# Attention and expert kernel: start-up and side work reordered, mask counts moved to ScalarE, mask rows copied by GpSimd

## The diff under test

ScalarE stores the key chunks 0 and 1 before it counts the first mask, and makes `any_row` itself by scaling; VectorE turns the counts into `any_key` by a comparison with 1500. VectorE copies the turned tokens and makes the queries before it converts the first mask. GpSimd's first mask copy waits for the first weighed queries. PE runs the interleaved projections two ahead and one a chunk, with no doubled ones, and spreads the second `any_row` after chunk 13. The mask rows of the second batch's pairs 4 to 7 are copied by GpSimd behind the weighing of the queries, not by DMA. ScalarE scales 6 weights after later units, VectorE the other 3, two of them behind divide(1).

```diff
@@ -53,8 +53,8 @@
 RSQRT_SEED = float(0x5f375a86 - 0x40000000 - 0x00400000)
 EPS = 1e-5
 LO_BY_POOL = (1, 3, 5)
-SCALE_AFTER = (3, 5, 7, 9, 11, 13, 15)
-BESIDE_TWICE = (0, 7, 8, 9)
+SCALE_AFTER = (4, 6, 8, 11, 13, 15)
+BESIDE_AHEAD = 2
 NPROB = 3
 NDOWN = 4
 LAG = 3
@@ -88,7 +88,7 @@
     spread = (row[:, None] == den[None]).astype(np.float32)
     skip = np.insert(np.eye(S, dtype=np.float32), QSPLIT, 0.0, axis=0)
     row_mask = np.zeros((P, S), np.float32)
-    row_mask[MROW:ROWS] = NK * skip
+    row_mask[MROW:ROWS] = skip
     halves = np.zeros((P, 2, S), np.float16)
     for h in range(2):
 
@@ -281,9 +281,6 @@
                     sp.dma_start(keys[r:MROW:NTERM, 1, :, 0:NK], k_pair[:, 1, part, :]).then_inc(k1_placed, 16)
 
             load_weights(2)
-            sp.wait_ge(s["mask1_made"], 1)
-            sp.dma_start(keys[MROW:P, 1, HP:PAIRS, 0:NK],
-                         keys[MROW:P, 1, 0:1, 0:NK].to_broadcast([MPAD, HP, NK])).then_inc(s["mask1_rest"], 16)
             sp.dma_start(pick_down[:, :, :], d["pick_down"]).then_inc(s["picks_loaded"], 16)
             for e in range(3, NE):
                 if e >= STAGED:
@@ -304,8 +301,6 @@
                 nc.scalar.activation(k_pair[:, 0, 0, chunk(c)], k0_bank[c][:, 0:width(c)], ACT.Identity,
                                      bias=k_bias).then_inc(s["k_hi_made"], 1)
 
-            act.wait_ge(s["first_loaded"], 16)
-            store_k0_hi(0)
             def store_v(b, c):
                 act.wait_ge(s["v_made"], NCH * b + c + 1)
                 act.wait_ge(s["v_set"], 2)
@@ -327,6 +322,13 @@
                 nc.scalar.activation(keys[MROW:ROWS, b, p, 0:NK], keys[MROW:ROWS, b, 0, 0:NK], ACT.Copy,
                                      accum_out=masked[MROW:ROWS, b:b + 1]).then_inc(s["mask_counted"], 1)
 
+            def make_any_row(b):
+
+                act.wait_ge(s["mask_counted"], b + 1)
+                act.wait_ge(s["early_loaded"], 16)
+                nc.scalar.activation(any_row[MROW:ROWS, b, :], row_mask[MROW:ROWS, :], ACT.Copy,
+                                     scale=masked[MROW:ROWS, b:b + 1]).then_inc(s["any_row_done"], 1)
+
             def scale_weights(e):
                 act.wait_ge(w_loaded[e % STAGED], 16 * (e // STAGED + 1))
                 w = w_raw[:, e % STAGED, :, :].rearrange("p m n -> p (m n)")
@@ -339,8 +341,11 @@
                                          ring[MROW * side:MROW * (side + 1), f, 0:2 * T].rearrange("r (p t) -> r p t", p=2),
                                          ACT.Copy).then_inc(s["queries_stored"], 1)
 
+            act.wait_ge(s["first_loaded"], 16)
+            store_k0_hi(0)
+            store_k0_hi(1)
             count_masked(0, HP - 1)
-            store_k0_hi(1)
+            make_any_row(0)
             store_queries(0)
             store_queries(1)
             store_k0_hi(2)
@@ -349,7 +354,8 @@
             for c in range(NCH):
                 store_k1(c)
             count_masked(1, 1)
-            for c in range(NCH):
+            make_any_row(1)
+            for c in range(NCH - 1):
                 store_v(1, c)
             nc.scalar.activation(tanh_g[:, :], gates[0:T, :], ACT.Tanh).then_inc(s["gates_tanh"], 1)
 
@@ -362,6 +368,7 @@
                     misc[ONEROW:ONEROW + 1, 0:UW], ACT.Copy).then_inc(s["max_copied"], 1)
 
             copy_max(0)
+            store_v(1, NCH - 1)
             for u in range(2 * B * UNITS):
                 if u % UNITS == UNITS - 1 and u + 1 < 2 * B * UNITS:
                     copy_max(u // UNITS + 1)
@@ -443,6 +450,7 @@
             pe.wait_ge(s["early_loaded"], 16)
             pe.wait_ge(s["ln_done"], 1)
             nc.tensor.transpose(st[:, 0, 0, 0:T], xn[:, :], ident[0:T, 0:T]).then_inc(s["ln_turned"], 1)
+            keep_clock(5)
             pe.wait_ge(s["ln_copied"], 1)
             nc.tensor.matmul(st[:, 0, 1, 0:T], w_q, xnT[:, :], start=True, stop=True).then_inc(s["q_made"], 1)
             pe.wait_ge(ctx0_loaded[1], 16)
@@ -462,8 +470,8 @@
             make_k(0, 2, k0_bank[2])
             pe.wait_ge(s["ctx_pad_set"], 1)
             pe.wait_ge(s["wv_loaded"], 16)
+            make_v(0, 0)
             spread_any(0)
-            make_v(0, 0)
 
             def score_chunk(g):
                 b, m = divmod(g, CHUNKS)
@@ -474,7 +482,7 @@
                 if m == HALF_CHUNKS:
                     pe.wait_ge(s["qrs_made"], b + 1)
                     if b:
-                        pe.wait_ge(s["mask1_rest"], 16)
+                        pe.wait_ge(s["mask1_rest"], 2)
                     else:
                         pe.wait_ge(s["mask0_rest"], 2)
                 if g < HALF_CHUNKS and p == 0:
@@ -514,6 +522,8 @@
                 if u == 0:
                     pe.wait_ge(s["key_pad_set"], 1)
                     pe.wait_ge(s["k1_stored"], 3)
+                    pe.wait_ge(s["v_stored"], NCH + 1)
+                if u == 1:
                     pe.wait_ge(s["v_stored"], NCH * B)
                 if u >= 2:
                     pe.wait_ge(s["exps_done"], u - 1)
@@ -586,17 +596,16 @@
                         pe.wait_ge(s["k1_stored"], 1)
                     make_v(1, c, (i % 2,))
 
-            i = 0
+            for i in range(BESIDE_AHEAD):
+                beside(i)
             for g in range(HALF_CHUNKS + 2):
                 score_chunk(g)
-                while i < min(g + 1 + sum(at <= g for at in BESIDE_TWICE), 2 * (2 * NCH + 2)):
-                    beside(i)
-                    i += 1
-                if g == HALF_CHUNKS - 1:
+                beside(g + BESIDE_AHEAD)
+                if g == HALF_CHUNKS:
                     turn_max(0)
-                    spread_any(1)
-            pe.wait_ge(s["v_stored"], NCH * B)
-            keep_clock(4, st[:, 1, 1, :])
+            pe.wait_ge(s["any_done"], 1)
+            keep_clock(4, pv)
+            spread_any(1)
             g = HALF_CHUNKS + 2
             for u in range(2 * B * UNITS):
                 score_tiles(u)
@@ -698,21 +707,12 @@
             dve.wait_ge(s["x_loaded"], 16)
             layer_norm(s["ln_step"]).then_inc(s["ln_done"], 1)
 
-            def make_any_row(b):
-
-                dve.wait_ge(s["mask_counted"], b + 1)
-                nc.vector.tensor_scalar(any_row[MROW:ROWS, b, :], row_mask[MROW:ROWS, :], masked[MROW:ROWS, b:b + 1],
-                                        None, ALU.is_gt).then_inc(s["any_row_done"], 1)
-
             def make_any(b):
                 dve.wait_ge(s["any_spread"], b + 1)
                 nc.vector.scalar_tensor_tensor(out=any_key[:, b, :, :],
-                                               in0=pv[:, 0:S].unsqueeze(1).to_broadcast([P, 2, S]), scalar=1.0,
-                                               in1=halves, op0=ALU.min, op1=ALU.mult).then_inc(s["any_done"], 1)
-
-            dve.wait_ge(mask_loaded[0], 16)
-            nc.vector.tensor_scalar(keys[MROW:P, 0, 0, 0:NK], mask_raw[MROW:P, 0, :], 0.0, None,
-                                    ALU.is_equal).then_inc(s["mask0_made"], 1)
+                                               in0=pv[:, 0:S].unsqueeze(1).to_broadcast([P, 2, S]),
+                                               scalar=float(NK), in1=halves, op0=ALU.is_lt, op1=ALU.mult).then_inc(s["any_done"], 1)
+
             dve.wait_ge(s["ln_turned"], 1)
             nc.vector.tensor_copy(xnT[:, :], st[:, 0, 0, 0:T]).then_inc(s["ln_copied"], 1)
 
@@ -732,12 +732,14 @@
             dve.wait_ge(s["q_hi_done"], 1)
             nc.vector.tensor_tensor(q_pair[:, 1, :], q_raw[:, :], q_pair[:, 0, :],
                                     ALU.subtract).then_inc(s["q_lo_done"], 1)
+            dve.wait_ge(mask_loaded[0], 16)
+            nc.vector.tensor_scalar(keys[MROW:P, 0, 0, 0:NK], mask_raw[MROW:P, 0, :], 0.0, None,
+                                    ALU.is_equal).then_inc(s["mask0_made"], 1)
+            store_k0_lo(1)
             dve.wait_ge(s["mask0_made"], 1)
             nc.vector.tensor_copy(keys[MROW:ROWS, 0, 1:HP - 1, 0:NK],
                                   keys[MROW:ROWS, 0, 0:1, 0:NK].to_broadcast([NR, HP - 2, NK]))\
                 .then_inc(s["mask0_spread"], 1)
-            make_any_row(0)
-            store_k0_lo(1)
             make_any(0)
 
             def weigh_queries(b, p0, p1, done):
@@ -795,9 +797,7 @@
                     dve.wait_ge(mask_loaded[1], 16)
                     nc.vector.tensor_scalar(keys[MROW:P, 1, 0, 0:NK], mask_raw[MROW:P, 1, :], 0.0, None,
                                             ALU.is_equal).then_inc(s["mask1_made"], 1)
-                if g == HALF_CHUNKS - 2:
-                    make_any_row(1)
-                if g == HALF_CHUNKS:
+                if g == HALF_CHUNKS + 1:
                     make_any(1)
                 if g in (2 * HALF_CHUNKS + 6, 3 * HALF_CHUNKS + 6):
                     sum_heads(g // HALF_CHUNKS - 2)
@@ -808,15 +808,14 @@
 
             scale_weights(len(SCALE_AFTER))
             divide(0)
-            scale_weights(len(SCALE_AFTER) + 1)
```

(10 more changed lines are left out.)

## What the kernel has to compute

```python
def kernel_math(x, ctx, mask, g_xattn, g_ffn, ...):      # x 16x56x128, ctx 16x1500x128, mask 16x56x1500
    h = layernorm(x)
    q, k, v = h @ qw.T + qb, ctx @ kw.T + kb, ctx @ vw.T + vb      # 16 heads of 8
    s = einsum("bhqd,bhkd->bhqk", q * 8 ** -0.5, k)
    s = where(mask[:, None] == 0, -1e9, s)
    x = x + tanh(g_xattn[0]) * (softmax(s) @ v @ ow.T + ob)
    f = layernorm(x)                                     # 896 tokens
    w = top2_normalised(sigmoid(f @ gate_w + bias))      # 8 experts
    ffn = 0.1 * shared_expert(f) + sum_e(0.1 * w_e * expert_e(f))  # 128 -> 512 -> 128, exact gelu
    return x + tanh(g_ffn[0]) * ffn / (max|ffn| + 1e-6)
```

## Baseline

| | |
|---|---|
| median of 3 runs | 96.33 us (96.01 to 96.38) |
| the profiled execution | 96.47 us |
| its span, slowest core | 94.6 us (cores 91.9 to 94.6) |
| mean granted TensorE clock of the cores | 0.925 (slowest core) to 0.995 |
| busy: PE / DVE / ACT / POOL | 83% / 74% / 59% / 55% |
| L761, reading a chunk's maximum, x48 | 31.3 us, mean 677 ns |
| L796, the second mask's conversion | 1.1 us |
| L935 and L955, two pairs of mask rows copied by GpSimd | 2683 and 2682 ns each |
| L285, four pairs of mask rows copied by DMA | 750 KB, 14.6 us to landing |
| GpSimd idle before its first weight (L975) | 5.6 us |

### Profiler output for the unedited kernel

The page is one execution under the profiler, slowest core; times in us unless marked ns, Lnnn a source line. Parts: engine busy times, 40 slices in busy tenths (PEclk is TensorE's granted clock), DMA queues, the critical chain, the costliest instruction groups (busy, mean ns, idle before and its releaser), DMA issues.

```text
span 94.6 us, 2601 instructions; the slowest of 8 cores (91.9 to 94.6 us)
## 1 busy us (share of the span) xinstructions
PE 78.4 (83%) x1062; PEld 59.6 (63%) x1062; DVE 69.6 (74%) x151; ACT 56.1 (59%) x101; POOL 52.3 (55%) x45
## 2 busy tenths in 40 slices
PE   5950789997954988999999999985997789999930
PEld 5830657974942654666666666764776779888720
DVE  4533895899695689888998899796415868897870
ACT  5102656559971235799989998982790039995000
POOL 7412821956991470079999999999980000435000
PEclk9998557999996558999999999999999999999998
DMA  1799966799999999991635554300000000000000
GB/s 44 121 267 275 341 141 173 130 233 280 337 229 202 203 220 194 182 171 62 234 123 144 203 216 93 133 7 0 7 0 0 0 7 0 0 7 0 0 0 24
DMA packets 5492, 11.84 MB, mean 125 GB/s; under 512 B 609, under 2 KB 2881, under 8 KB 5482
## 3 DMA queue, kind: packets, MB, share of 16 engines
q1 hardware_dynamic: 5338, 11.62, 49.7%
q10 hardware_dynamic: 144, 0.07, 0.3%
HBM read 7.79 MB, written 0.06 MB: 83 GB/s over the span
## 4 chain that ended last, share of the span: by engine, by line
PE 58%; DVE 18%; DMA 12%; SPq 5%; issue 3%; ACT 0%; DVEq 0%
PE ring L492 12%; PE pv L543 12%; PE st L523 11%; DMA mask_raw<-in_mask 7%; PE st L642 6%; DMA keys<-k_pair 5%; PE ring L659 4%; SPq L266 3%; DVE max_part L761 3%; DVE any_row L704 2%; PE st L416 2%; PE pv L659 2%; PE misc L659 2%; PE misc L504 2%; DVE q_pair L731 1%
## 5 line engine op out<-in xcount | busy, mean ns | idle before, releaser
L761 DVE TENSOR_REDUCE max_part<-ring 112x1 f32<-112x512 f32 (+1 forms) x48 | 31.3, 677 | 6.1 <-PE ring L492 5.9
L371 ACT ACTIVATE probs<-st 128x896 f32<-128x896 f32 x24 | 21.8, 914 | 9.0 <-PE st L523 8.8
L492 PE MATMUL ring<-keys,qrs 121*112 121x512 f16 (+1 forms) x48 | 19.9, 428 | 1.3 <-DMA keys<-k_pair 0.7
L977 POOL TENSOR_TENSOR w_pair<-w_raw,w_pair 128x1024 f16<-128x1024 f32 x9 | 19.2, 2136 | 0.7
L543 PE MATMUL pv<-probs,v_ext 128*32 128x112 f32 (+1 forms) x384 | 14.2, 265 | 1.4 <-DVE sums L778 1.4
L523 PEld LDWEIGHTS st<-qrs,keys 121*128 121x128 f16 x192 | 12.4, 105 | 3.1 <-issue 1.1
L523 PE MATMUL st<-qrs,keys 121*128 121x112 f16 x192 | 14.3, 220 | 0.0
L975 POOL CAST w_pair<-w_raw 128x1024 f16<-128x1024 f32 x9 | 10.3, 1141 | 5.7 <-ACT w_raw L333 5.6
L543 PEld LDWEIGHTS pv<-probs,v_ext 128*32 128x32 f32 (+1 forms) x384 | 8.6, 109 | 5.2 <-issue 3.1
L981 POOL TENSOR_TENSOR hid_pair<-hid,hid_pair 128x448 f16<-128x448 f32 x3 | 3.4, 1148 | 12.4 <-DVE hid_pair L880 12.4
L492 PEld LDWEIGHTS ring<-keys,qrs 121*112 121x112 f16 x48 | 6.5, 137 | 6.0 <-DVE max_part L761 2.3
(11 more groups left out here) (129 smaller groups left out, 112.3 us busy)
## 6 DMA issues: line engine op xcount, KB each, us to landing
w_raw<-in_w SPq DMA_DIRECT2D x9, 512.0 KB, 4.6
keys<-k_pair SPq DMA_DIRECT2D x4, 375.0 KB, 7.9
keys<-k_pair SPq DMA_DIRECT2D x8, 128.0 KB, 3.0
mask_raw<-in_mask SPq DMA_DIRECT2D x2, 375.0 KB, 6.0
ctx_in<-in_ctx SPq DMA_DIRECT2D x1, 750.0 KB, 8.7
keys<-keys SPq DMA_DIRECT2D x1, 750.0 KB, 14.6
ctx_in<-in_ctx SPq DMA_DIRECT2D x2, 256.0 KB, 5.4
keys<-k_pair SPq DMA_DIRECT2D x4, 119.0 KB, 5.0
```

The source lines that it names most:

```text
L371: nc.scalar.activation(probs[:, u % NPROB, :, :], st[:, u % 2, :, 0:UW], ACT.Exp).then_inc(s["exps_done"], 1)
L492: nc.tensor.matmul(ring[0:QW, g % 2, 0:width(c)], qrs[0:ROWS, b, p, :, :].rearrange("r h q -> r (h q)"), keys[0:ROWS, b, p, chunk(c)], sta ...
L761: nc.vector.tensor_reduce(max_part[:, b * PAIRS + p, c:c + 1], ring[0:QW, g % 2, 0:width(c)], AX.X, ALU.max).then_inc(s["max_read"], 1)
L977: nc.gpsimd.tensor_tensor(w_pair[:, e, :, 1, :], w, w_pair[:, e, :, 0, :], ALU.subtract).then_inc(s["w_split"], 1)
```

## Expected

Start-up and twelve chunks, paced by VectorE's 0.68 us maxima, delay all behind them, a PE-bound stretch and the experts. 2 (start-up) + 3 (chunks) - 0.7 (keys) + 0.9 (tail) + 0.5 (clock) = 5.7 us: 96.33 to 90.6, range 88.6 to 92.9.

## Timing with the edit

The edit saved 4.1% of the run time.

The changed kernel took 93.33 us (median of 4 runs, 91.99 to 93.96) against 96.23 us in the same session: the ratio is 0.9587, 95% interval 0.9506 to 0.9668, so 3.2 to 4.8 us faster. The ratio leaves out two of the four runs (93.94 and 93.96), in which the cores of one die were granted a lower clock than those of the other; by it the time is 96.33 x 0.9587 = 92.4 us.

A forecast was written before the change was run, and what follows sets the result against it.

The forecast's parts named there:

- the side: Whole kernel: faster, slower or within 0.5% of the kernel before; chances 0.94 faster, 0.03 within 0.5%, 0.03 slower.
- The chunks: Twelve chunks up to unit 0: PE keeps up with VectorE's 0.68 us a maximum, 9.3 us against 12.4, about 3 off.
- The held step: Second batch's any_row among the twelve chunks: 2.00 us on VectorE, ending with GpSimd's copy; on ScalarE it leaves VectorE's queue.
- Start-up: Before the first chunk: turned tokens and query path go ahead of the mask conversion, queries weighed 2 us earlier, not 2.6.
- keys that DMA brings hardly earlier: Landings of the keys, set against the earlier work: 0.7 us of the gain taken back.
- The keys of the second batch: Part of the counter-case: with GpSimd's weight splits they come late enough to give back all of the head start.
- Tail: After the units: the 2.27 us scale that held the head sums moves behind divide(1), 1.2 us off, less 0.3.
- the two scales ahead of divide(2): VectorE's tail: 0.3 us taken off the gain for them; in the counter-case they hold the projection 2 us.
- Clock: Low-clock stretch in which unit 0 took 0.95 us: less idling of PE spares part of it, 0.5 us.
- The strongest way to the other side: Second batch's keys and GpSimd's weight splits late, two scales holding the projection 2 us: 97.0 us; slower had chance 0.03.

## Looking back

### Why the prediction was right on the side and too low on the time

The prediction was 90.6 us, in a range of 88.6 to 92.9. By the ratio to the kernel before (0.9587) the time is 92.4 us, inside it; the plain median of four runs, 93.33, is above it. The gain was 4.0 us, not 5.7.

**Main cause.** VectorE no longer makes `any_row` of the second batch, the small step (57x56 elements) between the count of a query's masked keys and its spreading over the partitions. Of the 4.2 us by which the median core reached its last operation sooner, 3.0 lie in the twelve chunks ahead of the first unit (12.94 to 9.95 us), most of them behind chunk 8, where this step stood: from chunk 8 to the merged maxima it was 5.75 us before and 3.88 after. Before, on six of eight cores VectorE was held in the step until GpSimd's copy of mask rows ended, 1.29 to 2.70 us in all. With this step alone moved to ScalarE in the old kernel this part fell to 3.97 us, and the twelve chunks to 10.78, by 2.2.

**The rest of the twelve chunks.** The first eight took 6.53 us instead of 7.19. Their end is set by a transfer: chunk 8 started 0.04 us behind the landing of the third part of the keys on seven of eight cores before and six of eight after. These keys landed 1.4 us earlier (23.46 to 22.11), the first chunk came 0.45 earlier. The earlier landing goes with the new order of the start-up, for with the first mask converted first again they landed at 23.41.

**The even spacing of the value and key projections** is not shown as a cause of its own. Put alone into the old kernel it left the part from chunk 8 on at 6.11 us and cost 5 us in all (101.57 us): its first pieces held up the first chunk, its last ones ScalarE's copy of the maxima, and on seven of eight cores PE then ran at half clock at the first units; the core that kept full clock had a span only 1.2 us above the median of the old kernel. With the old, doubled spacing put back in the changed kernel the twelve chunks took 11.66 us, 1.7 more, but six of eight cores were granted 0.50 to 0.66 of the clock in the first of them; the two at full clock took 10.96 and 11.04, against 9.90 for the changed kernel's cores at full clock. So the spacing is worth about 1.1 us where the other parts are in place, and helps to keep the clock.

**The chunks.** The forecast was 3 us less, 2.00 us of a step that ends with GpSimd's copy and the rest by PE keeping up with VectorE: twelve reads of 0.68 us and a mask conversion, 9.3 us. The size was right (3.0), in part by luck. The held step was right. But VectorE's reads do not bound the first eight chunks, as the wait for the third keys does, and the second mask's conversion, taken as 1.1 us, took 1.69 (median), beside GpSimd's subtraction of keys.

**Start-up: the step that failed.** The prediction counted 2 us for the weighed queries, let them all reach the first chunk, and took back only 0.7 us for keys that DMA brings hardly earlier. The queries came 2.1 us earlier; the first chunk came only 0.45 us earlier, so that late keys cost 1.6 us. It needs the first keys, whose last transfer landed at 15.42 us before and at 15.49 after; on six of eight cores the first chunk started 0.13 to 0.14 us behind it. Their four transfers stand behind loads issued before them. With the 750 KB load of the second context issued behind them, they landed at 12.66 us, and the first chunk started at 14.20 us instead of 15.93. The twelve chunks then took 2.4 us more, as the third keys landed 1.2 us later: an earlier first chunk brings nothing when chunk 8 waits for a landing that comes no earlier. The Trainium skill, in "DMA: Bandwidth & Descriptors", section "Two DMAs through the same engine are not ordered", says that descriptors within one queue of an engine start in order, but are pipelined. This run fits that, with those 1.7 us; it does not tell whether the order held the keys back or a shared rate. On the slowest core the keys landed at 16.86 us, so that its first chunk started later than before (17.00 against 16.63 us), and it was granted 0.58 of the clock over its first chunks.

**The keys of the second batch** were feared to come late enough to take back more. On seven of eight cores hardly anything was lost for them; core 6 lost 1.2 us. That GpSimd and no longer DMA copies the mask rows is part of why: with these rows brought by DMA again the unit stretch took 28.19 us, 1.3 more, and on all eight cores that batch's first chunk started 0.20 us behind the last transfer of its keys, which took 9.45 us to land instead of 8.32; on one core PE stood idle 1.97 us. The old kernel with only `any_row` moved met the same wait on six cores and kept 0.6 of its 2.2 us.

**Tail.** 1.2 less 0.3 us were forecast. The way from the last copy of maxima to the attention result became 1.1 us shorter, but the layer norm behind it 0.36 longer, as GpSimd's last split now reaches into it: 0.7 us net. The price of the two scales ahead of divide(2) that was feared did not show as such. With the old order put back the first part was 0.75 us longer and the second 0.36 shorter.

**Clock.** 0.5 us were forecast, from less low clock at the first units. The units did become 0.4 us shorter, but not by that on most cores: six of eight were granted full clock there before too. On three cores at full clock the second exponential started 2.10 us behind the first before, on three after 1.76 to 1.77, which makes up most of it. Against that stand 0.4 us more between the merged maxima and unit 0, which were not forecast. The slowest core did gain at its units (28.19 to 26.84 us, granted 0.64 before), but lost more at its first chunks, where it was now granted 0.58 (11.63 us for its twelve chunks, against a median of 9.90 at full clock). That 0.5 and 0.4 agree is luck. In sum, the forecast of 2 - 0.7 for the start-up, 3 for the chunks, 0.9 for the tail and 0.5 for the clock stands against 0.45, 3.0, 0.7 and nothing net, which is 4.2 us.

**The strongest way to the other side** was GpSimd, 5.4 us later, holding the experts. It did not come about: the two copies filled idle time, and the expert stretch took 15.26 us against 15.25.

**Not isolated** are the dummy matmuls that keep PE busy: the change puts five more ahead of the query projection and moves the four ahead of the first unit. No run undoes these alone.

### What to carry to other kernels

Ask of a lead what the next consumer waits for besides, and what the one after it waits for: here the queries came 2.1 us earlier and met keys that did not, and even a first chunk 1.7 us earlier still met the third keys eight chunks on. A short operation that is held behind another engine's long one is best moved to an engine that isn't, since its place in time is a matter of 0.1 us. Compare stretches at equal granted clock before a cause is named: of 1.7 us that seemed to be spacing, 0.6 went with the clock. And price an operation moved off the DMA queues after the other gains: 750 KB were harmless on seven of eight cores of the slower kernel and cost 1.3 us in the faster one.

### What the runs showed of the hardware

VectorE's step on 57x56 elements took 0.25 us when it began 0.1 us ahead of GpSimd's copy, and up to 2.70 when it began behind it, ending when the copy did (on core 1 before 26.84 + 2.00 = 28.84 us against 26.12 + 2.68 = 28.80). The first-come order, not the size, set its price. ScalarE's took 0.34 us inside the same copy, and VectorE's reads of PSUM kept their 677 ns. The Trainium skill, in "SBUF — State Buffer", section "SBUF: two separate sides", describes an exclusive lock on a port pair shared by VectorE and GpSimd, which goes for the whole instruction to whichever starts first, where VectorE's operation is of a kind that needs the pair, and from which ScalarE is free. VectorE's and ScalarE's numbers agree; on GpSimd's side no wait shows, as a copy that began 0.14 us before the end of VectorE's step still took 2.69 us.

A transfer issued later lengthened one issued earlier: the last key transfer of the second batch took 9.45 us to land with a 750 KB copy issued behind it, and 8.32 without.

The cores of one program differed by 3.0 us: core 1 idled 2.71 us ahead of its first chunk and ran the first chunks at a granted clock of 0.58, core 0 idled 1.37 us and ran them at 1.00. Of the 3.0 us, 1.6 are the later first chunk (17.00 against 15.43, its keys landed late), and 1.9 the slower twelve chunks; core 1's units were 0.4 shorter. The length of that one idle time does not decide the clock: with the mask rows by DMA a core idled 2.29 us there and was granted 1.00, with the doubled spacing one idled 1.84 and was granted 0.61.
